# A transformer layer with routed experts on one core: the shared expert's two layers set six units apart, fewer pauses among the row sends, and half of the last normalisation brought forward

## The chip, the cores and the metric

The kernel runs on one core of a Trainium2 chip. The metric is the device time of one execution in microseconds; of several runs the median is given. In the profile PE is TensorE (matrix products), PEld its weight loads, DVE is VectorE, ACT is ScalarE, POOL is GpSimd and SP is SyncE, which here only issues transfers.

## The reference

4096 tokens of 128 numbers pass through attention (16 heads of 8), a residual sum and a layer norm without gain. The result, x below, goes through a mixture of experts, and again a residual sum and a layer norm:

```python
shared = new_gelu(xf @ Wfc_s + bfc_s) @ Wproj_s + bproj_s
logits = xf @ Wr
probs = jax.nn.softmax(logits, axis=-1)
topk_p, topk_i = jax.lax.top_k(probs, TOP_K)
topk_p = topk_p / jnp.sum(topk_p, axis=-1, keepdims=True)
...
for e in range(N_EXPERTS):
    h = new_gelu(xf @ Wfc[e] + bfc[e]) @ Wproj[e] + bproj[e]
    routed = routed + h * gate[:, e:e + 1]
...
x = _layernorm(x + _L0_ffn_ref(...), axis=-1)
```

There are eight routed experts, two per token, and one shared expert that every token passes; the hidden width is 512.

## The kernel before, in words

Attention comes first and is not changed. It leaves x for 32 tiles of 128 tokens in `x1_all`. The tokens are routed in two shares of sixteen tiles each (`SHARES`), the first share during the end of attention. All the rest is in `share_route_and_normalise`, one program for each engine, with every wait written by hand. `GROUP` is four tiles, so there are eight groups.

**Placing.** Each token has two slots, one per chosen expert, in the DRAM tensor `slots`. A slot block is 256 slots of one expert; there are 39 blocks. GpSimd sends the token rows to their slots: `Placer.send` issues one indirect transfer (L1335) for 128 rows, 64 in all. Four go out during attention, and sixty after it. After every `PAUSE_EVERY` sends GpSimd waits until all rows sent so far have landed. Sends 33 to 48 need the first slot table of the second share, sends 49 to 64 its second table (`router.place(LAST_SHARE, 0)` and `(LAST_SHARE, 1)` on VectorE).

**The shared expert.** It is cut into 32 units, i = 4 g + c: group g, and a quarter c of the hidden width. For a unit TensorE makes the first layer (`shared_fc`, three products of 128x512), ScalarE the gelu (L1625) and the high half in f16 (L1630), VectorE the low half by a subtraction (`shared_low`, L1690). A projection (`shared_proj`, thirteen products of 128x128, one tile of tokens) needs the halves of all four units of its group, and VectorE adds its result to `x1_all` (`add`, L1695, one tile). The halves live in a ring of eight units in `hid16`. TensorE's order is: the four units of group 0, then for each later group its four units, each followed by one projection of the group before. Between these steps VectorE also does the second share's routing: choice, gate, count, rank and slot tables, then the table of block experts (`make_table`) and copies of the biases (`copy_biases`).

**The blocks.** SyncE loads the first nine blocks (`FULL_BLOCKS`; they hold tokens of the first share only) as soon as sends 1 to 32 have landed, and the other thirty, in three transfers, when sends 33 to 64 have landed. For each block TensorE turns the rows, makes the first layer and, three blocks later, the projection. VectorE takes the turned rows (L1723) and cuts the hidden values into two halves (L1730, L1732), ScalarE does the gelu (L1638) and weighs the result (`weigh`, L1646) into `gated`, a ring of eight. GpSimd scatters the result to the DRAM tensor `results` (`send_result`, L1484), two sends a block.

**The end.** When all 78 result sends have landed, SyncE reads the eight groups of results back (`load_results`, L1454). For each group GpSimd adds the two results of a token (`sum_experts`, L1490), VectorE adds them to `x1_all` and finds mean and variance (`find_moments`, L1738 to L1746), GpSimd makes the inverse root (`invert_root`, L1496), VectorE the shift (`make_shift`, L1751), ScalarE the normalised rows (L1652), and SyncE writes them out (L1458).

Of the kernel before, what the change touches and what calls it, by code (L numbers as in the profile page):

```python
# [7 lines left out]
F16 = mybir.dt.float16  # L8
ACT = mybir.ActivationFunctionType
ALU = mybir.AluOpType  # L10
# [3 lines left out]
D = 128  # L14
# [871 lines left out]
EXPERTS = 8  # L886
SHARED = EXPERTS
ALL = EXPERTS + 1
HIDDEN = 512
# [467 lines left out]
def share_route_and_normalise(nc, a):  # L1357

    ctx = ExitStack()
    with ctx:  # L1360
# [24 lines left out]
        gated = sb("gated", [P, RING, 2, D])  # L1385
        passed = gated[0:1].rearrange("p n h d -> p (n h d)")[:, 0:TABLE_LEN * SETS * EXPERTS].rearrange("p (n l) -> p n l", l=SETS * EXPERTS)
        expert_f = sb("expert_f", [1, TABLE_LEN])
# [34 lines left out]
        def parts_of(g):  # L1422
# [11 lines left out]
        results_in = [sem(f"results_in{g}") for g in range(GROUPS)]  # L1434
        half_made, both_made, totals, scale2_done, shifts_made, normed, out_written = (
            sem("half_made"), sem("both_made"), sem("totals"), sem("scale2_done"), sem("shifts_made"), sem("normed"),
            sem("out_written"))
# [7 lines left out]
        @block.sync  # L1445
        def _(sp):
            slots = a["slots"].rearrange("(s p) r -> p s r", p=P)
            results = a["results"].rearrange("(p g n) d -> p g (n d)", p=P, g=GROUPS)

            def load_slots(lo, hi, landed):  # L1450
                sp.dma_start(rows_in[:, lo:hi], slots[:, lo:hi]).then_inc(landed, 16)  # L1451

            def load_results(g):
                sp.dma_start(experts(g), results[:, g]).then_inc(results_in[g], 16)  # L1454

            def write_out(g):
                sp.wait_ge(normed, GROUP * (g + 1))
                sp.dma_start(a["out"][g * GROUP * P:(g + 1) * GROUP * P].rearrange("(t p) d -> p t d", p=P), parts_of(g)[:, :, 0])\  # L1458
                  .then_inc(out_written, 16)

            copy_rows(sp, a, LAST_GROUP)
            sp.wait_ge(a["rows_placed"][0], 16 * TOP * SHARES[0][1])
            load_slots(0, FIRST, first_loaded)
            load_slots(FIRST, FULL, full_loaded)
            sp.wait_ge(a["rows_placed"][1], 16 * TOP * (TOKEN_TILES - SHARES[0][1]))
            for lo in range(FULL, SLOT_TILES, LOAD):
                load_slots(lo, min(lo + LOAD, SLOT_TILES), rest_loaded)
            for buf in range(RING):
                sp.wait_ge(sent[buf], 32 * times_sent(buf, SLOT_BLOCKS))
            for g in range(GROUPS):  # L1470
                load_results(g)
            for g in range(GROUPS):
                write_out(g)
            sp.wait_ge(out_written, 16 * GROUPS)

        @block.gpsimd
        def _(pool):
# [21 lines left out]
            for n in range(SLOT_BLOCKS):  # L1499
                send_result(n)  # L1500
            sum_experts(0)
            for g in range(GROUPS):
                if g + 1 < GROUPS:
                    sum_experts(g + 1)
                invert_root(g)

        @block.tensor
        def _(pe):
            table = {}

            def shared_fc(g, c):

                i, tiles = g * CHUNKS + c, slice(g * GROUP, (g + 1) * GROUP)
                lo, hi = FC + c * P, FC + (c + 1) * P
# [58 lines left out]
            def proj(n):  # L1573
                e = table[n]
                pe.wait_ge(hidden_low, UNITS + n + 1)
                if n < 2:
                    pe.wait_ge(added, TOKEN_TILES + n - 1)
                else:
                    pe.wait_ge(gated_made, 2 * n - 2)
# [13 lines left out]
            pe.wait_ge(a["weights_low"], 2 * ALL + 2)  # L1593
            for c in range(CHUNKS):
                shared_fc(0, c)
            pe.wait_ge(turned_taken, 1)
            group_logits(nc, pe, a, logit_ps, LAST_GROUP).then_inc(logits_ready, 1)
            for g in range(1, GROUPS):
                for c in range(CHUNKS):
                    shared_fc(g, c)  # L1600
                    shared_proj((g - 1) * GROUP + c)
                if g == 1:
                    pe.wait_ge(logits_taken, 1)
                    share_counts(nc, pe, a, LAST_SHARE, ahead_ps, total_ps).then_inc(counts_ready, 1)
            for k in range(GROUP):
                shared_proj(LAST_GROUP * GROUP + k)
            pe.wait_ge(counts_taken, 1)
# [12 lines left out]
        def _(act):  # L1620
            def shared_unit(i):
                act.wait_ge(hidden_ready, i + 1)
                if i >= 4:
                    act.wait_ge(hidden_low, i - 3)
                nc.scalar.activation(hid[:, unit_cols(i)], h_ps[:, unit_cols(i)], ACT.Gelu_apprx_tanh, scale=1.0 / UNIT,  # L1625
                                     bias=b_units[:, SHARED, i % CHUNKS:i % CHUNKS + 1]).then_inc(activated, 1)
                if i >= 8:
                    act.wait_ge(projected, GROUP * (i // CHUNKS - 1))
                act.wait_ge(activated, i + 1)
# [19 lines left out]
            def normalise(g):  # L1649
# [13 lines left out]
              .then_inc(logits_taken, 1)  # L1663
            for i in range(2, 6):
                shared_unit(i)
            share_gap(nc, act, a, LAST_SHARE)
            shared_unit(6)
            shared_unit(7)
            act.wait_ge(counts_ready, 1)
            take_share_counts(nc, a, LAST_SHARE, ahead_ps, total_ps).then_inc(counts_taken, 1)  # L1670
            for i in range(8, UNITS):
                shared_unit(i)
# [9 lines left out]
        def _(dve):  # L1682
# [3 lines left out]
            def shared_low(i):  # L1686
                dve.wait_ge(hidden_high, i + 1)
                if i >= 8:
                    dve.wait_ge(projected, GROUP * (i // CHUNKS - 1))
# [3 lines left out]
            def add(j):  # L1693
                dve.wait_ge(projected, j + 1)
                nc.vector.scalar_tensor_tensor(out=x1_all[:, j:j + 1], in0=y_ps[:, j % 2:j % 2 + 1, 0:D], scalar=1.0 / W_UNIT,  # L1695
                                               in1=x1_all[:, j:j + 1], op0=ALU.mult, op1=ALU.add).then_inc(added, 1)

# [28 lines left out]
            def halve(n):  # L1726
# [6 lines left out]
                  .then_inc(hidden_low, 1)  # L1733

            def find_moments(g):
                total = x1_all[:, g * GROUP:(g + 1) * GROUP]
                dve.wait_ge(both_made, g + 1)
                nc.vector.tensor_tensor(total, total, parts_of(g)[:, :, 0], ALU.add).then_inc(totals, 1)  # L1738
# [15 lines left out]

            shared_low(0)
            shared_low(1)
            dve.wait_ge(logits_taken, 1)
            router.pick(LAST_SHARE, 0)
            shared_low(2)
            router.pick(LAST_SHARE, 1)  # L1760
            shared_low(3)
            add(0)
            shared_low(4)
            router.gate(LAST_SHARE)
            for i in range(5, 8):
                add(i - 4)
                shared_low(i)
            dve.wait_ge(counts_taken, 1)
            router.reserve(LAST_SHARE)
            add(4)  # L1770
            shared_low(8)
            router.rank(LAST_SHARE)
            add(5)
            shared_low(9)
            router.place(LAST_SHARE, 0)
            add(6)
            shared_low(10)
            router.place(LAST_SHARE, 1)
            add(7)
            shared_low(11)  # L1780
            make_table()
            dve.wait_ge(a["units_in"], 16)
            for i in range(12, UNITS):
                add(i - 4)
                shared_low(i)
                if i in (16, 19, 22, 25, 28):
                    copy_biases((i - 16) // 3 * 8)
            for j in range(UNITS - 4, TOKEN_TILES):
                add(j)
            for n in range(SLOT_BLOCKS + FC_LAG):  # L1790
                if n < SLOT_BLOCKS:
                    take_slots(n)
                if n >= FC_LAG:
                    halve(n - FC_LAG)
            for g in range(GROUPS):
                find_moments(g)
                if g >= 1:
                    make_shift(g - 1)
            make_shift(GROUPS - 1)

# [65 lines left out]
```

## Time and profile before

| what | value |
|---|---|
| median of 3 runs | 543.66 us (542.79 to 543.91) |
| the profiled execution's own time | 543.71 us |
| its span in the profile | 542.0 us |
| TensorE, VectorE, ScalarE, GpSimd busy | 78%, 67%, 61%, 61% of the span |
| attention | to about 276 us |
| placing sends after it | 276.8 to 378.7 us |
| load of the last thirty blocks | 383.4 to 397.2 us |
| last result send | ends at 502.6 us |
| last step of VectorE on the last group | about 532.9 us |

The span runs from the first to the last instruction on the core; the time of a run is a little longer. Busy times are sums over the span, and each stretch has its own limit, so the table says little without the views by stretch and in order of time that stand below.

### The profile page before, as it was taken

What the parts mean: (1) busy time and instruction counts of PE and PEld (TensorE: products, weight loads), DVE (VectorE), ACT (ScalarE), POOL (GpSimd) and SP (SyncE); (2) the same over time, 40 slices, a digit from 0 to 9 for tenths busy, and PEclk for the clock granted to TensorE, in tenths of its full rate; (3) what the DMA queues carried; (4) which work ended last, traced back from release to release, by engine and by line L of the source; (5) the groups of instructions that cost most, each with busy time, mean ns of one, the idle gap of its engine ahead of it and who ended that gap; (6) DMA issues with size and microseconds to landing.
All of it is one profiled execution on the core that took longest, in us unless ns stands there. A gap on an engine that the chain in (4) does not pass through costs nothing. (4 is left out here: it accounts for less than half of the span.)

```text
span 542.0 us, 13730 instructions
## 1 busy us (share of the span) xinstructions
PE 420.4 (78%) x4871; PEld 279.2 (52%) x4871; DVE 362.5 (67%) x783; ACT 330.5 (61%) x624; POOL 332.1 (61%) x433
## 2 busy tenths in 40 slices
PE   5999999999999999999646678784069999996000
PEld 2444555555555555455324455684069999996000
DVE  3558888788878787886625876574027777774492
ACT  1147888787878888877155577463026767674063
POOL 5412677373747586654566674667717787877492
PEclk9999999999999999999867999998569999999555
DMA  3222553546355654311011123101931111110732
GB/s 88 80 70 78 153 149 101 142 112 167 110 169 149 167 143 132 93 45 41 16 44 45 40 52 114 46 31 45 267 94 41 45 46 38 38 30 25 286 102 77
DMA packets 63109, 50.25 MB, mean 93 GB/s; under 512 B 7338, under 2 KB 54580, under 8 KB 63044
## 3 DMA queue, kind: packets, MB, share of 16 engines
q1 hardware_dynamic: 58500, 40.91, 26.2%
q0 software_dynamic: 4544, 8.47, 4.8%
q8 instruction: 42, 0.69, 0.5%
q14 instruction: 23, 0.19, 0.1%
HBM read 24.96 MB, written 22.95 MB: 88 GB/s over the span
## 5 line engine op out<-in xcount | busy, mean ns | idle before, releaser
L553 DVE TENSOR_REDUCE row_max<-s_ps 128x2 f32<-128x512 f32 x256 | 164.8, 682 | 47.2 <-PE s_ps L684 45.2
L413 ACT ACTIVATE probs<-ring_ps 128x1024 f32<-128x1024 f32 x128 | 130.8, 1022 | 47.1 <-PE ring_ps L702 46.7
L1484 POOL DMA_INDIRECT results<-gated,rows_in x78 | 89.9, 1153 | 34.0 <-issue 23.6
L1638 ACT ACTIVATE hid<-h_ps,bias 128x256 f32<-128x256 f32 x156 | 61.1, 474 | 68.0 <-PE h_ps L1570 68.0
L1335 POOL DMA_INDIRECT slots<-rows,slot_at x64 | 68.9, 1077 | 38.8 <-DMA slots<-rows,slot_at 22.8
L684 PE MATMUL s_ps<-qk_stack 24*128 24x256 f16 x512 | 83.4, 270 | 7.5 <-DVE row_max L553 3.1
L702 PE MATMUL ring_ps<-qk_stack 26*128 26x256 f16 x512 | 83.0, 271 | 0.0
L720 PE MATMUL av_ps<-probs,v_aug 128*32 128x256 f32 x1024 | 68.5, 385 | 0.0
L684 PEld LDWEIGHTS s_ps<-qk_stack 24*128 24x128 f16 x512 | 33.9, 92 | 61.8 <-issue 32.3
L1588 PE MATMUL y_ps<-w,hid 128*128 x312 | 58.6, 222 | 0.0
L1589 PE MATMUL y_ps<-w,hid 128*128 x312 | 58.4, 221 | 0.0
L1587 PE MATMUL y_ps<-w,hid 128*128 x312 | 58.1, 222 | 0.0
L316 POOL TENSOR_SCALAR max_scaled<-row_max 128x16 f32<-128x16 f32 x32 | 6.6, 205 | 74.0 <-DVE row_max L553 73.6
L1730 DVE TENSOR_SCALAR hid<-hid 128x1024 f16<-128x1024 f32 x39 | 27.2, 699 | 34.5 <-ACT hid L1638 34.5
L1732 DVE SCALAR_TENSOR_TENSOR hid<-hid 128x1024 f16<-128x1024 f32 x39 | 47.8, 1225 | 1.3
L1568 PE MATMUL h_ps<-rows,w 128*128 128x256 f16 x156 | 43.1, 276 | 2.8 <-DVE rows L1723 2.8
L667 PE MATMUL ring_ps<-blank 128*128 128x512 f16 x155 | 44.1, 398 | 1.3 <-ACT probs L413 1.3
L1570 PE MATMUL h_ps<-rows,w 128*128 128x256 f16 x156 | 43.1, 276 | 0.0
L1569 PE MATMUL h_ps<-rows,w 128*128 128x256 f16 x156 | 43.1, 276 | 0.0
L720 PEld LDWEIGHTS av_ps<-probs,v_aug 128*32 128x32 f32 x1024 | 26.7, 109 | 24.3 <-issue 7.6
L702 PEld LDWEIGHTS ring_ps<-qk_stack 26*128 26x128 f16 x512 | 34.0, 92 | 2.2 <-issue 1.3
L1557 PE MATMUL t_ps<-ident_h,rows_in 128*128 128x128 f16 x156 | 15.1, 221 | 25.1 <-DMA rows_in<-slots 25.1
(209 smaller groups left out, 969.7 us busy)
## 6 DMA issues: line engine op xcount, KB each, us to landing
qk_stack<-qk_rows SPq DMA_DIRECT2D x64, 96.0 KB
slots<-empty_row SPq DMA_DIRECT2D x13, 390.0 KB, 5.2
qk_rows<-qk_parts SPq DMA_DIRECT2D x16, 256.0 KB, 2.6
rows<-results SPq DMA_DIRECT2D x8, 512.0 KB, 6.7
rows_in<-slots SPq DMA_DIRECT2D x3, 1300.0 KB, 11.6
w_stage<-in_w_fc SPq DMA_DIRECT2D x9, 256.0 KB, 3.2
w_stage<-in_w_proj SPq DMA_DIRECT2D x9, 256.0 KB, 3.7
x_t<-in_x_t SPq DMA_DIRECT2D x16, 128.0 KB, 2.2
```

Of the source, the lines that this page charges most:

```text
L413: nc.scalar.activation(probs[:, n % PROBS], ring(key), ACT.Exp, scale=SCORE_SCALE).then_inc(ring_emptied, 1)
L553: nc.vector.tensor_reduce(row_max[:, h], s1_ps[:, h % 2], AX_X, ALU.max, negate=True).then_inc(max_done, 1)
L684: mm = nc.tensor.matmul(s1_ps[:, h % 2, t], band_of(q_stack, b, h, TERM_ROWS)[:, t * P:(t + 1) * P], band_of(k_stack, b, h, TERM_ROWS), st ...
L702: mm = nc.tensor.matmul(ring(("pair", b.n, p))[:, n % 2, t], band_of(k_stack, b, h, rows)[:, t * P:(t + 1) * P], band_of(q_stack, b, h, ro ...
L720: mm = nc.tensor.matmul(av_ps[32 * j:32 * j + 32, r], v_aug[:, b.par, t, s * HALF + r * 4 + j], probs[:, (PAIRS * b.n + 2 * n + j // 2) % ...
L1335: nc.gpsimd.indirect_dma_start(out=a["slots"][:, :], out_offset=bass.IndirectOffsetOnAxis(ap=a["slot_at"][:, k, tile:tile + 1], axis=0), i ...
L1484: nc.gpsimd.indirect_dma_start(out=a["results"][:, :], out_offset=bass.IndirectOffsetOnAxis(ap=rows_in[:, 2 * n + half, DEST:DEST + 1].bit ...
L1587: nc.tensor.matmul(to, high, one_of(w16[:, 0], e, lo, hi), start=False, stop=False)
L1588: nc.tensor.matmul(to, high, one_of(w16[:, 1], e, lo, hi), start=False, stop=False)
L1589: mm = nc.tensor.matmul(to, low, one_of(w16[:, 0], e, lo, hi), start=False, stop=(c == CHUNKS - 1))
L1638: mm = nc.scalar.activation(hid[:, cols], h_ps[:, cols], ACT.Gelu_apprx_tanh, scale=1.0 / UNIT, bias=bias[:, n, c:c + 1])
L1732: nc.vector.scalar_tensor_tensor(out=low, in0=whole, scalar=X_UNIT, in1=high, op0=ALU.mult, op1=ALU.subtract)\
```

## The change

It has four parts. `PAUSE_EVERY` goes from 5 to 8. The shared expert's projection follows its unit by six (`SHARED_LAG`), the ring of halves holds twelve units (the last four lie in `gated`, which nothing else uses yet), a group's four projections share one buffer `y_ps[:, g % 2]`, and VectorE adds all four tiles in one instruction of 128x512; the routing steps are spread between the units in smaller pieces, and most copies of biases move into the block loop. SyncE reads the first four groups of results (`EARLY_GROUPS`) once the first 23 blocks (`EARLY_BLOCKS`: all that can hold tokens of the first share) have been sent and have landed. VectorE, not GpSimd, sums the pairs of those four groups (`sum_early`) and finds their moments right after its last block; GpSimd makes their four inverse roots after its last send, ahead of its first sum. The table of block experts is worked out in the place of late rows, so SyncE's load of the thirty blocks also waits for `table_made`.

```diff
-PAUSE_EVERY = 5
+PAUSE_EVERY = 8
+EARLY_BLOCKS = TOP * SHARES[0][1] // 2 + EXPERTS - 1
+EARLY_GROUPS = SHARES[0][1] // GROUP
...
+        UNIT_RING, SHARED_LAG, COUNT_UNIT = 12, 6, 10
...
         def unit_half(i, part):
-            return hid16[:, (i % 8 * 2 + part) * HIDDEN:(i % 8 * 2 + part + 1) * HIDDEN]
+            slot = i % UNIT_RING * 2 + part
+            home = hid16 if slot < 16 else gated_halves
+            return home[:, slot % 16 * HIDDEN:(slot % 16 + 1) * HIDDEN]
...
             sp.wait_ge(a["rows_placed"][1], 16 * TOP * (TOKEN_TILES - SHARES[0][1]))
+            sp.wait_ge(table_made, 1)
             for lo in range(FULL, SLOT_TILES, LOAD):
                 load_slots(lo, min(lo + LOAD, SLOT_TILES), rest_loaded)
             for buf in range(RING):
+                sp.wait_ge(sent[buf], 32 * times_sent(buf, EARLY_BLOCKS))
+            for g in range(EARLY_GROUPS):
+                load_results(g)
+            for buf in range(RING):
                 sp.wait_ge(sent[buf], 32 * times_sent(buf, SLOT_BLOCKS))
-            for g in range(GROUPS):
+            for g in range(EARLY_GROUPS, GROUPS):
                 load_results(g)
...
             for n in range(SLOT_BLOCKS):
                 send_result(n)
-            sum_experts(0)
-            for g in range(GROUPS):
+            for g in range(EARLY_GROUPS):
+                invert_root(g)
+            sum_experts(EARLY_GROUPS)
+            for g in range(EARLY_GROUPS, GROUPS):
                 if g + 1 < GROUPS:
                     sum_experts(g + 1)
                 invert_root(g)
...
-                g, k, to = j // GROUP, j % GROUP, y_ps[:, j % 2, 0:D]
+                g, k = j // GROUP, j % GROUP
+                to = y_ps[:, g % 2, k * D:(k + 1) * D]
                 pe.wait_ge(hidden_low, CHUNKS * (g + 1))
-                if j >= 2:
-                    pe.wait_ge(added, j - 1)
+                if g >= 2 and k == 0:
+                    pe.wait_ge(added, g - 1)
...
-            for g in range(1, GROUPS):
-                for c in range(CHUNKS):
-                    shared_fc(g, c)
-                    shared_proj((g - 1) * GROUP + c)
+            for i in range(UNITS + SHARED_LAG):
+                if i < UNITS:
+                    shared_fc(i)
...
+                if i >= SHARED_LAG:
+                    shared_proj(i - SHARED_LAG)
...
+            def sum_early(g):
+                dve.wait_ge(results_in[g], 16)
+                nc.vector.tensor_tensor(parts_of(g)[:, :, 0], parts_of(g)[:, :, 0], parts_of(g)[:, :, 1], ALU.add)\
+                  .then_inc(early_made, 1)
...
             for g in range(GROUPS):
+                if g < EARLY_GROUPS:
+                    sum_early(g)
                 find_moments(g)
-                if g >= 1:
+                if 1 <= g != EARLY_GROUPS:
                     make_shift(g - 1)
+                if g == EARLY_GROUPS - 1:
+                    make_shift(g)
             make_shift(GROUPS - 1)
```

GpSimd's sends 26 to 48 before, with the semaphores that each waits for (`rows_placed0` and `rows_placed1` are the pauses, `slots_known` the slot tables):

```order
L1335 DMA slots<-rows,slot_at 9984x130 [waits rows_placed0]
L1335 DMA slots<-rows,slot_at 9984x130 x4
L1335 DMA slots<-rows,slot_at 9984x130 [waits rows_placed0]
L1335 DMA slots<-rows,slot_at 9984x130
L1335 DMA slots<-rows,slot_at 9984x130 [waits slots_emptied1,slots_known]
L1335 DMA slots<-rows,slot_at 9984x130 x2
L1335 DMA slots<-rows,slot_at 9984x130 [waits rows_placed1]
L1335 DMA slots<-rows,slot_at 9984x130 x4
L1335 DMA slots<-rows,slot_at 9984x130 [waits rows_placed1]
L1335 DMA slots<-rows,slot_at 9984x130 x4
L1335 DMA slots<-rows,slot_at 9984x130 [waits rows_placed1]
L1335 DMA slots<-rows,slot_at 9984x130 x2
```

Sends 25 to 48 in the change:

```order
L1337 DMA slots<-rows,slot_at 9984x130 [waits rows_placed0]
L1337 DMA slots<-rows,slot_at 9984x130 x7
L1337 DMA slots<-rows,slot_at 9984x130 [waits slots_emptied1,slots_known,rows_placed0]
L1337 DMA slots<-rows,slot_at 9984x130 x7
L1337 DMA slots<-rows,slot_at 9984x130 [waits rows_placed1]
L1337 DMA slots<-rows,slot_at 9984x130 x7
```

A pause now stands ahead of every eighth send, and the pause after send 32, the last of the first share, falls together with the wait for the second share's first slot table.

VectorE's order around that slot table (`slot_at`, L1288 before) in the shared stage, before; the first subtraction here is that of unit 8:

```order
L1690 SCALAR_TENSOR_TENSOR hid<-hid 128x512 [waits projected,hidden_high]
L1263 TENSOR_TENSOR base<-up_to,in_tile 128x128
L1264 TENSOR_TENSOR base<-base 128x128 [waits routed]
L1265 TENSOR_TENSOR rank<-ahead_of,base 128x128 [waits routed]
L1272 TENSOR_TENSOR over<-rank,end 128x128 [waits routed]
L1273 TENSOR_TENSOR over<-over,delta 128x128 [waits routed]
L1274 TENSOR_TENSOR rank<-rank,over 128x128 [waits routed]
L1695 SCALAR_TENSOR_TENSOR x_all<-y_ps,x_all 128x128 [waits projected,routed]
L1690 SCALAR_TENSOR_TENSOR hid<-hid 128x512 [waits projected,hidden_high]
L1286 TENSOR_TENSOR over<-rank,hot 128x128
L1287 TENSOR_REDUCE first<-over 128x16 [waits routed]
L1288 CAST slot_at<-first 128x16 [waits routed]
```

In the change, from the subtraction of unit 16 on (`slot_at` is L1290, the subtraction L1704, the sum of four tiles L1710):

```order
L1704 SCALAR_TENSOR_TENSOR hid<-hid 128x512 [waits projected,hidden_high,routed]
L1274 TENSOR_TENSOR over<-rank,end 128x128
L1275 TENSOR_TENSOR over<-over,delta 128x128 [waits routed]
L1276 TENSOR_TENSOR rank<-rank,over 128x128 [waits routed]
L1704 SCALAR_TENSOR_TENSOR hid<-hid 128x512 [waits projected,hidden_high,routed]
L1710 SCALAR_TENSOR_TENSOR x_all<-y_ps,x_all 128x512 [waits projected]
L1704 SCALAR_TENSOR_TENSOR hid<-hid 128x512 [waits projected,hidden_high]
L1288 TENSOR_TENSOR over<-rank,hot 128x128
L1289 TENSOR_REDUCE first<-over 128x16 [waits routed]
L1290 CAST slot_at<-first 128x16 [waits routed]
```

Before, the first table follows the subtraction of unit 9; in the change it follows that of unit 18, and the sums are one of 128x512 for a group.

VectorE's order after its last block before, first group:

```order
L1732 SCALAR_TENSOR_TENSOR hid<-hid 128x1024 [waits hidden_high]
L1738 TENSOR_TENSOR x_all<-x_all,rows 128x512 [waits both_made]
L1741 BN_STATS stats<-x_all 128x6 [waits totals]
L1741 BN_STATS stats<-x_all 128x6 x3
L1744 BN_AGGR mean_var<-stats 128x2 [waits totals]
L1744 BN_AGGR mean_var<-stats 128x2 x3
L1746 TENSOR_SCALAR var_eps<-mean_var 128x4 [waits totals]
L1738 TENSOR_TENSOR x_all<-x_all,rows 128x512 [waits both_made]
```

The same place in the change, from the last step of group 0 on (L1752 is the pair sum, L1761 the addition to `x1_all`, L1774 the shift); group 0 has the same instructions ahead of these, right after the last block:

```order
L1769 TENSOR_SCALAR var_eps<-mean_var 128x4 [waits totals]
L1752 TENSOR_TENSOR rows<-rows 128x4x128 [waits results_in1]
L1761 TENSOR_TENSOR x_all<-x_all,rows 128x512 [waits early_made]
L1764 BN_STATS stats<-x_all 128x6 [waits totals]
L1764 BN_STATS stats<-x_all 128x6 x3
L1767 BN_AGGR mean_var<-stats 128x2 [waits totals]
L1767 BN_AGGR mean_var<-stats 128x2 x3
L1769 TENSOR_SCALAR var_eps<-mean_var 128x4 [waits totals]
L1774 SCALAR_TENSOR_TENSOR shift<-mean_var,rstd 128x4 [waits scale2_done]
L1752 TENSOR_TENSOR rows<-rows 128x4x128 [waits results_in2]
```

Before, the first instruction after the last block is the addition of group 0 (L1738), which waits for GpSimd's sum (`both_made`); now two pair sums and two additions come ahead of the first wait for an inverse root (`scale2_done`).

## Rows read from the trace of the kernel before

**Rows 1.** The page's part 4: share of the span by engine and line.

```profile
POOL slots L1335 10%; POOL results L1484 9%; DMA slots<-rows,slot_at 5%; DMA rows_in<-slots 3%; DVE stats L1741 1%; DVE x_all L1738 1%; DVE var_eps L1746 1%; DMA rows<-results 1%; DVE mean_var L1744 1%; SPq L1451 1%; ACT rows L1652 1%; DMA results<-gated,rows_in 0%; POOL rows L1490 0%; POOLq L1484 0%; PE h_ps L1570 0%
```

**Rows 2.** Busy time by engine in stretches, columns in its first line.

```profile
core 0: us, PE busy (x) PEld busy (x) DVE busy (x) ACT busy (x) POOL busy (x), PEclk, DMA share, GB/s
350.00:377.00 27.00, 19.73 (x262) 18.16 (x260) 17.67 (x23) 15.50 (x44) 18.57 (x16) 0.97 0.12 39
377.00:397.00 20.00, 0.00 (x0) 0.00 (x0) 0.00 (x0) 0.00 (x0) 13.17 (x14) 0.50 0.88 246
397.00:500.00 103.00, 99.61 (x1350) 93.73 (x1350) 69.74 (x92) 66.53 (x190) 76.11 (x64) 0.97 0.11 36
```

**Rows 3.** Groups by line, GpSimd, 276 to 379 us: busy, mean ns, idle time, releasers.

```profile
L1335 POOL DMA_INDIRECT slots<-rows,slot_at x60 | 64.8, 1080 | 37.7 <-DMA slots<-rows,slot_at 22.8 <-issue 14.9
```

**Rows 4.** Order of time, GpSimd: start us, us, what, [idle before <- releaser].

```profile
287.17 0.96 POOL L1335 DMA_INDIRECT slots<-rows,slot_at  x1 [1.65 <-DMA slots<-rows,slot_at]
...
314.74 1.29 POOL L1335 DMA_INDIRECT slots<-rows,slot_at  x1 [0.30 <-issue]
...
321.92 0.96 POOL L1335 DMA_INDIRECT slots<-rows,slot_at  x1 [0.30 <-issue]
...
330.50 0.95 POOL L1335 DMA_INDIRECT slots<-rows,slot_at  x1 [5.04 <-DMA slots<-rows,slot_at]
...
377.71 0.96 POOL L1335 DMA_INDIRECT slots<-rows,slot_at  x1 [0.31 <-issue]
```

**Rows 5.** Chain of waits, 376 to 412 us: start us, us, what.

```profile
377.71 2.52 DMA slots<-rows,slot_at
...
383.39 13.77 DMA rows_in<-slots
```

**Rows 6.** Order of time, VectorE, shared stage.

```profile
305.94 0.17 DVE L1288 CAST slot_at<-first 128x16 uint32<-128x16 f32 x1
...
314.52 0.68 DVE L1690 SCALAR_TENSOR_TENSOR hid<-hid 128x512 f16<-128x512 f32 x1
```

**Rows 7.** Order of time, TensorE, shared stage: first instructions of four steps.

```profile
290.07 0.63 PE L1517 MATMUL h_ps<-x,w 128*128 128x512 f16 x1
...
292.74 0.63 PE L1517 MATMUL h_ps<-x,w 128*128 128x512 f16 x1
...
299.15 0.23 PE L1528 MATMUL y_ps<-b,pick 128*128 128x128 f16 x1 [1.63 <-DVE hid L1690]
...
300.53 0.22 PE L1528 MATMUL y_ps<-b,pick 128*128 128x128 f16 x1
```

**Rows 8.** Order of time, VectorE, end of the block loop and after it.

```profile
494.04 1.23 DVE L1732 SCALAR_TENSOR_TENSOR hid<-hid 128x1024 f16<-128x1024 f32 x1
509.04 1.79 DVE L1738 TENSOR_TENSOR x_all<-x_all,rows 128x512 f32<-128x512 f32 x1 [13.77 <-POOL rows L1490]
...
512.27 0.69 DVE L1738 TENSOR_TENSOR x_all<-x_all,rows 128x512 f32<-128x512 f32 x1
512.99 0.87 DVE L1741 BATCH_NORM_STATS2 stats<-x_all 128x6 f32<-128x128 f32 x4
513.89 0.38 DVE L1744 BATCH_NORM_AGGREGATE mean_var<-stats 128x2 f32<-128x6 f32 x4
...
531.35 0.17 DVE L1746 TENSOR_SCALAR var_eps<-mean_var 128x4 f32<-128x4 f32 x1
```

**Rows 9.** Order of time, GpSimd, end of the block loop and after it.

```profile
501.61 0.98 POOL L1484 DMA_INDIRECT results<-gated,rows_in  x1 [0.30 <-issue]
507.75 2.54 POOL L1490 TENSOR_TENSOR rows<-rows 128x512 f32<-128x512 f32 x2 [5.16 <-DMA rows<-results]
...
531.67 1.01 POOL L1496 TENSOR_TENSOR rstd<-var_eps,minus_half 128x4 f32<-128x4 f32 x1 [0.79 <-DVE var_eps L1746]
```

**Rows 10.** Groups by line, GpSimd, 404 to 495 us.

```profile
L1484 POOL DMA_INDIRECT results<-gated,rows_in x60 | 72.2, 1203 | 28.5 <-issue 18.1 <-ACT gated L1646 10.4
```

**Rows 11.** Groups by line, GpSimd, 495 to 503 us.

```profile
L1484 POOL DMA_INDIRECT results<-gated,rows_in x6 | 5.9, 982 | 1.8 <-issue 1.8
```

More of the change, by code:

```diff
@@ L1663, in _ @@
               .then_inc(logits_taken, 1)
-            for i in range(2, 6):
+            for i in range(2, COUNT_UNIT - 1):
                 shared_unit(i)
             share_gap(nc, act, a, LAST_SHARE)
-            shared_unit(6)
-            shared_unit(7)
+            shared_unit(COUNT_UNIT - 1)
+            shared_unit(COUNT_UNIT)
             act.wait_ge(counts_ready, 1)
             take_share_counts(nc, a, LAST_SHARE, ahead_ps, total_ps).then_inc(counts_taken, 1)
-            for i in range(8, UNITS):
+            for i in range(COUNT_UNIT + 1, UNITS):
                 shared_unit(i)
@@ L1687, in shared_low, with add @@
                 dve.wait_ge(hidden_high, i + 1)
[L1688 to L1689 removed]
+                if i >= UNIT_RING:
+                    dve.wait_ge(projected, GROUP * (i // CHUNKS - 2))
                 nc.vector.scalar_tensor_tensor(out=unit_half(i, 1), in0=hid[:, unit_cols(i)], scalar=X_UNIT, in1=unit_half(i, 0),
                                                op0=ALU.mult, op1=ALU.subtract).then_inc(hidden_low, 1)
[L1693 to L1696, printed above, removed]
+            def add(g):
+                dve.wait_ge(projected, GROUP * (g + 1))
+                total = x1_all[:, g * GROUP:(g + 1) * GROUP].rearrange("p t d -> p (t d)")
+                nc.vector.scalar_tensor_tensor(out=total, in0=y_ps[:, g % 2], scalar=1.0 / W_UNIT, in1=total, op0=ALU.mult,
+                                               op1=ALU.add).then_inc(added, 1)
             def make_table():
@@ L1756, in _ @@
             shared_low(1)
+            shared_low(2)
             dve.wait_ge(logits_taken, 1)
-            router.pick(LAST_SHARE, 0)
-            shared_low(2)
-            router.pick(LAST_SHARE, 1)
+            router.find(LAST_SHARE, 0)
             shared_low(3)
+            router.mark(LAST_SHARE)
+            shared_low(4)
+            router.settle(LAST_SHARE, 0)
+            router.find(LAST_SHARE, 1)
+            shared_low(5)
+            router.mark(LAST_SHARE)
+            shared_low(6)
@@ L1762, in _ @@
+            router.settle(LAST_SHARE, 1)
+            shared_low(7)
+            shared_low(8)
+            shared_low(9)
             add(0)
-            shared_low(4)
+            shared_low(10)
             router.gate(LAST_SHARE)
-            for i in range(5, 8):
-                add(i - 4)
-                shared_low(i)
[L1768 to L1781, printed above, removed]
-            dve.wait_ge(a["units_in"], 16)
[L1783 to L1789, printed above, removed]
+            shared_low(11)
@@ new lines, in _ @@
+            dve.wait_ge(counts_taken, 1)
+            router.tally(LAST_SHARE)
+            shared_low(12)
+            router.claim(LAST_SHARE)
+            shared_low(13)
+            add(1)
+            shared_low(14)
+            router.offset(LAST_SHARE)
+            shared_low(15)
+            router.order(LAST_SHARE)
+            shared_low(16)
+            router.jump(LAST_SHARE)
+            shared_low(17)
+            add(2)
+            shared_low(18)
+            router.place(LAST_SHARE, 0)
@@ L1790, in _ @@
+            shared_low(19)
+            router.place(LAST_SHARE, 1)
+            shared_low(20)
+            shared_low(21)
+            add(3)
+            make_table()
+            for i in range(22, UNITS):
+                shared_low(i)
+                if i % CHUNKS == 1:
+                    add(i // CHUNKS - 2)
+            dve.wait_ge(a["units_in"], 16)
+            copy_biases(0)
+            add(GROUPS - 2)
+            copy_biases(8)
+            add(GROUPS - 1)
             for n in range(SLOT_BLOCKS + FC_LAG):
@@ L1792, in _ @@
                     take_slots(n)
+                if n % 8 == 4 and n + 12 < SLOT_BLOCKS:
+                    copy_biases(n + 12)
                 if n >= FC_LAG:
```

35 lines of the change are left out of this document (19 added, 16 removed).

## The prediction

> **What bounds the kernel now.** I began with the chain that ended last. Its largest pieces belong to GpSimd: the sends that place token rows in the expert slots, and the sends of results [rows 1]. TensorE's products hardly appear in it, so a faster TensorE is worth nothing by itself. The view by stretches says where each engine has nothing to do: from 377 to 397 us TensorE, VectorE and ScalarE are all at 0.00 while the DMA engines are busy at 0.88; from 397 to 500 TensorE is busy 99.61 of 103 us [rows 2]. So the end is set by three things in a row. First the sixty placing sends, which start at about 276 us and end at 378.7 (377.71 + 0.96) [rows 4]. Then one landing of 2.52 and a load of 13.77 us [rows 5], which brings the last thirty blocks. Then those blocks and the end: last result sent at 502.6 (501.61 + 0.98), first result back and summed on GpSimd from 507.75 [rows 9], and VectorE's eight groups from 509.04 to 531.52 (531.35 + 0.17) [rows 8]. What the change gains must be gained in the sends or behind the blocks.
>
> The sum is made against the profiled execution's own time, 543.71 us for a span of 542.0; it lies 0.05 above the median of the runs, 543.66.
>
> **The placing sends (pause at every eighth instead of every fifth).** The sixty sends after the attention stage are busy 64.8 us and idle 37.7: 22.8 in twelve waits for landed rows, 14.9 in plain gaps of 0.30 [rows 3]. One of the twelve took 5.04, the one that met the load of the first nine blocks [rows 4]; the other eleven make (22.8 - 5.04) / 11 = 1.61. With a pause after sends 8, 16, ..., 56 there are seven ahead of the last send, 11.3 us; five become plain gaps, 1.5. Gain: 22.8 - 11.3 - 1.5 = **10.0 us**, if no pause meets the load. The load now starts with the pause after send 32, and the next pause comes eight sends, over 10 us, later, so I take it as clear. If it still costs 5.04, the gain is 6.6.
>
> **The shared stage (lag six, ring of twelve).** In the old order TensorE needs the last unit of a group right after making it, and stands still for it: 1.63 us before one first projection [rows 7]. A step (one unit and one projection) takes 1.38 us at TensorE's full clock of 2.4 GHz (299.15 to 300.53) and 2.67 at 1.2 GHz (290.07 to 292.74) [rows 7]. With six units between them the steps can follow at about 1.38: 26 steps are 36 us from about 285, and with six last projections and ScalarE's table loads the stage should end near 330. I cost this at 0 on the path: TensorE then waits longer for the last load instead. Its cover is the idle stretch of 20 us, and nine blocks at 3.4 us (103 us for thirty [rows 2]) end near 361, well before the load lands. The same holds for the eight wide sums in place of 32 narrow ones and for the bias copies moved into the loop: eight copies of 128x4, at about 0.17 each (the 128x4 instruction of [rows 8]), are 1.4 us in a loop where VectorE is idle 33 of 103 us [rows 2].
>
> The denser stage does touch the sends. A send that starts while VectorE subtracts (0.68 from 314.52 [rows 6]) took 1.29 instead of 0.96 [rows 4]. The mean of the sixty is 1.080 [rows 3]; in the block loop, where VectorE holds longer instructions, it is 1.203 [rows 10]; with VectorE idle 0.982 [rows 11]. About thirty sends fall in the denser stage. The bounds are (1.203 - 1.080) x 30 = 3.7 lost and, since the nine blocks now end before the last dozen sends, (1.080 - 0.96) x 12 = 1.4 won; I take **1.5 us lost**, nearer the first because VectorE's share of that stage rises.
>
> **Four groups ahead of the last results.** Their slots lie in the first 23 blocks, so their results can be read back while the other sixteen blocks run. VectorE is free from 495.27 (494.04 + 1.23) and stood idle 13.77 us there [rows 8]. On the old clock it now does per early group a pair sum (0.69, taken from the addition of the same shape), the addition 0.69, statistics 0.87 and 0.38, the last step 0.17 [rows 8]: 2.8 us. Two groups are done at 500.9. Then it must wait for the first inverse root, which is queued on GpSimd behind all sends. Six sends now meet VectorE at work: 6 x (1.203 - 0.982) = 1.3 [rows 10, 11], so they end at 503.9; root 1.01 [rows 9] and shift 0.17 give 505.1; the other two early groups 5.8, 510.9; the fourth root 1.01, 511.9; GpSimd's sum of group 4, 1.27 [rows 9], 513.2. Its data, read from 505, is there. Before, the first group took 3.23 (509.04 to 512.27) and the seven others 19.25 together, 2.75 each [rows 8]. Four late groups: 3.23 + 3 x 2.75 = 11.5, so 524.7 instead of 531.5: **6.8 us gained**. What follows, ScalarE's last results and the write, stays. Without the meeting of sends and VectorE it would be 8.1; with all six sends as long as the one of 1.29 [rows 4], 2.0 instead of 1.3, it would be 6.1.
>
> Against this part stands a rule of the Trainium skill ("SBUF — State Buffer", Who interferes with whom): a VectorE instruction with two SBUF inputs contends with a GpSimd instruction that reads SBUF, and the second to start blocks fully until the first is done. By it the four two-input instructions of the first two early groups could hold up the last sends by 4 x 0.69 = 2.8 us instead of 1.3, and the time would be 529.9; the send of 1.29 above agrees in kind.
>
> **The sum.** 543.7 - 10.0 + 1.5 - 6.8 = **528.4 us**. The best ends together: 10.0 + 1.4 + 8.1 = 19.5 gained, 524.2. The worst: 6.6 - 3.7 + 6.1 = 9.0, 534.7.
>
> **Rivals.** (1) *Slot numbers come late.* The second share's first slot table now stands behind unit 18; before it was written at 305.94 [rows 6] and wanted at 321.92 [rows 4]. Two fewer pauses by then, at 1.31 each over a gap, and half the loss above make it wanted at about 320. At 1.38 a step it is there near 311; at 1.2 GHz for the whole way, 13 x 2.67 from about 285, it comes at 321 or later, with table loads on ScalarE up to 325. That gives 530 to 533.4. Against it: the clock was back at 2.4 GHz by 299 already [rows 7]. (2) *The sends give back more*: the pause at the load keeps its 5.04 and the contention is at its bound: 528.4 + 3.4 + 2.2 = 534.0. For it speaks that a load of over a megabyte does hold landings up. (3) *The early groups start no earlier*, because their results come back late: only 8.5 gained, 535.2. Against it: block 23 is sent some sixteen blocks, over 45 us, before they are wanted. (4) *Less contention than now*, the last sends alone: about 525. (5) *Slower.* Eight transfers outstanding land later than five: if each of the seven waits takes the 5.04 of the one that met traffic, 7 x 4.74 = 33.2 replace 22.8 - 3.6 = 19.2, 14.0 lost; with 1.5 lost and 6.8 gained, 552.4. It turns slower once a wait is above (19.2 - 1.5 + 6.8) / 7 + 0.30 = 3.8 us. Against it: eleven of twelve were near 1.6, which is one landing less the send, and the result sends run with no pauses at all. (6) *No change*: both gains fall to the bounds and one is eaten by a wait I don't see.
>
> **How the numbers follow.** The forecast case (525.5 to 531.5) 0.60; (1) 0.10; (2) 0.12; (3) 0.04; (4) 0.08; (5) 0.04; (6) 0.02. The range from 524.0 to 534.5 takes in the forecast, (1), (2) and (4), down to the best ends, and leaves out (3), (5), (6) and a little beside them. A measurement of this kernel can tell about 0.2%, 1.1 us, from no change: faster 0.94, same 0.02, slower 0.04.
>
> **What would show it.** Right: the last placing send ends near 370; no 5 us pause; the shared stage ends near 330 and the nine blocks near 361; TensorE stands idle longer than before, until about 389; VectorE works on two groups before GpSimd's last send and then waits for a root; four groups, not eight, after the last load, VectorE's last step near 516. Wrong: a placing send waiting for the slot table, pauses well above 1.6, the thirty blocks taking more than the 105 us from 397 to 502.6, or TensorE busy until the last load lands, which would make the shared stage part of the path.

## The result, and the profile after

The change takes 526.22 us (523.15 to 535.06 over ten runs) against 542.28 for the kernel before (539.45 to 544.84, ten runs): a ratio of 0.970, 95% interval 0.9665 to 0.9735. Runs more than 1.5% above the fastest of their kernel, as the one of 535.06, are left out of this and every ratio below. The forecast was 528.4, in a range of 524.0 to 534.5. The profiled execution of the change took 529.19 us, for a span of 527.4.

The two profiles do not begin their last stage at the same time, though attention is the same code. The stage begins with a small memset on GpSimd: at 276.08 us before, at 277.70 after, and between 275.4 and 282.6 in the profiles of all kernels here. So I compare from that point: to the end of the span it is 265.9 us before and 249.7 after, 16.2 less, where the medians differ by 16.1.

The sixty placing sends after attention, GpSimd's groups by line, 277 to 374 us, of after (busy us, mean ns of one, idle time before and what ended it):

```profile
L1337 POOL DMA_INDIRECT slots<-rows,slot_at x60 | 66.2, 1103 | 28.5 <-issue 16.4 <-DMA slots<-rows,slot_at 9.8 <-ACT gated L1660 2.3
```

Against [rows 3] the idle time falls by 9.2 us and the busy time grows by 1.4, so 7.8 are gained. The mean of a send is longer; that is what the change pays. GpSimd in order of time, after, placing sends and then the end of the result sends:

```profile
292.82 1.37 POOL L1337 DMA_INDIRECT slots<-rows,slot_at  x1 [0.30 <-issue]
294.50 0.96 POOL L1337 DMA_INDIRECT slots<-rows,slot_at  x1 [0.30 <-issue]
...
322.72 0.96 POOL L1337 DMA_INDIRECT slots<-rows,slot_at  x1 [1.61 <-DMA slots<-rows,slot_at]
...
334.90 0.96 POOL L1337 DMA_INDIRECT slots<-rows,slot_at  x1 [1.60 <-DMA slots<-rows,slot_at]
...
361.72 1.96 POOL L1337 DMA_INDIRECT slots<-rows,slot_at  x1 [2.29 <-ACT gated L1660]
...
371.55 0.96 POOL L1337 DMA_INDIRECT slots<-rows,slot_at  x1 [0.30 <-issue]
...
491.39 0.98 POOL L1496 DMA_INDIRECT results<-gated,rows_in  x1 [0.30 <-issue]
492.68 1.25 POOL L1496 DMA_INDIRECT results<-gated,rows_in  x1 [0.30 <-issue]
...
495.52 0.98 POOL L1496 DMA_INDIRECT results<-gated,rows_in  x1 [0.31 <-issue]
496.50 2.07 POOL L1508 TENSOR_TENSOR rstd<-var_eps,minus_half 128x4 f32<-128x4 f32 x2
```

The pause at 334.90, the one nearest to the load of the first nine blocks, is a plain 1.60; the 5.04 of [rows 4] is gone. Six pauses took 1.58 to 1.75. The seventh, at 361.72, shows 2.29 and names ScalarE's `gated`. The program has no such wait there: after every eighth send it waits for landed rows, and the name is only the event that came last by the profile. The chain of waits, 330 to 395 us, takes this name at its word:

```profile
361.25 0.37 ACT gated L1660
361.72 1.96 POOL slots L1337
...
371.55 2.41 DMA slots<-rows,slot_at
373.98 0.36 SPq L1458
374.38 2.62 SPq L1458
377.05 13.79 DMA rows_in<-slots
390.88 0.61 PE t_ps L1573 x4
```

Behind 361.72 it is the same chain as [rows 5]: last send, landing, load, restart of TensorE. Ahead of it the chain steps over to ScalarE and then TensorE, which is why the page's shares look so unlike [rows 1]:

```profile
PE h_ps L1584 3%; PE y_ps L1604 3%; PE h_ps L1586 3%; PE h_ps L1585 3%; PE y_ps L1603 3%; PE y_ps L1605 3%; DMA rows_in<-slots 3%; PE t_ps L1573 2%; ACT hid L1639 1%; POOL slots L1337 1%; DVE stats L1764 1%; DVE x_all L1761 1%; PE y_ps L1598 1%; PE y_ps L1550 1%; PE y_ps L1549 1%
```

The placing sends seem to have fallen from 10% of the chain to 1%. They have not left the path, as the run without pauses will show (e6). One falsely named releaser is enough to move a chain to another engine. The view by stretches, with the columns of [rows 2], shows the bound better:

```profile
360.00:372.00 12.00, 0.95 (x16) 0.78 (x15) 2.11 (x3) 1.49 (x5) 8.15 (x8) 0.73 0.13 44
372.00:389.00 17.00, 0.00 (x0) 0.00 (x0) 0.00 (x0) 0.00 (x0) 11.42 (x13) 0.50 0.94 258
389.00:492.00 103.00, 99.49 (x1350) 93.63 (x1350) 73.91 (x119) 66.58 (x190) 75.78 (x64) 0.96 0.19 61
```

From 361 us TensorE has nothing to do while GpSimd still sends. Its first product of the last thirty blocks, before and then after, shows the wait ahead of it:

```profile
397.22 0.61 PE L1557 MATMUL t_ps<-ident_h,rows_in 128*128 128x128 f16 x4 [25.10 <-DMA rows_in<-slots]
```

```profile
390.88 0.61 PE L1573 MATMUL t_ps<-ident_h,rows_in 128*128 128x128 f16 x4 [29.93 <-DMA rows_in<-slots]
```

The thirty blocks take what they took: 98.05 us from the restart to VectorE's last halving before, 98.00 after (390.88 to 488.88). VectorE in order of time, end of the block loop and after it, after:

```profile
487.66 1.22 DVE L1747 SCALAR_TENSOR_TENSOR hid<-hid 128x1024 f16<-128x1024 f32 x1
488.80 0.71 DVE L1752 TENSOR_TENSOR rows<-rows 128x512 f32<-128x512 f32 x1
...
492.38 0.69 DVE L1761 TENSOR_TENSOR x_all<-x_all,rows 128x512 f32<-128x512 f32 x1
...
494.43 0.17 DVE L1769 TENSOR_SCALAR var_eps<-mean_var 128x4 f32<-128x4 f32 x1
497.62 0.16 DVE L1774 SCALAR_TENSOR_TENSOR shift<-mean_var,rstd 128x4 f32<-128x4 f32 x1 [3.02 <-POOL rstd L1508]
...
505.96 1.73 DVE L1761 TENSOR_TENSOR x_all<-x_all,rows 128x512 f32<-128x512 f32 x1
...
516.83 0.17 DVE L1769 TENSOR_SCALAR var_eps<-mean_var 128x4 f32<-128x4 f32 x1
```

Where [rows 8] has 13.77 us of idle time, VectorE now does two groups at once, waits 3.02 for the first root, does two more, and begins group 4 at 505.96. From its last halving to the last group's `var_eps` it is 28.12 us (488.88 to 517.00), before 36.25 (495.27 to 531.52): 8.1 gained. With the 7.8 above that is 15.9 of the 16.2.

### The profile page after: what moved, and what is told of

Its sections match the earlier page's. It is cut to its first block and busy times, and to the rows that moved or that the text cites. A ratio compares the mean times of both kernels' runs of the same rounds, so it can differ in the third digit from the quotient of the medians.

```text
span 527.4 us, 13680 instructions
## 1 busy us (share of the span) xinstructions
PE 422.1 (80%) x4871; PEld 280.2 (53%) x4871; DVE 359.4 (68%) x763; ACT 329.0 (62%) x624; POOL 327.6 (62%) x429
## 5 line engine op out<-in xcount | busy, mean ns | idle before, releaser
L1337 POOL DMA_INDIRECT slots<-rows,slot_at x64 | 70.3, 1098 | 29.6 <-issue 17.3
L684 PEld LDWEIGHTS s_ps<-qk_stack 24*128 24x128 f16 x512 | 33.8, 92 | 61.8 <-issue 32.4
L1745 DVE TENSOR_SCALAR hid<-hid 128x1024 f16<-128x1024 f32 x39 | 27.4, 702 | 33.9 <-ACT hid L1652 33.7
L1738 DVE COPY rows<-t_ps 128x512 f16<-128x512 f16 x39 | 16.2, 417 | 28.7 <-PE t_ps L1573 28.7
```

The source lines that it names most:

```text
L684: mm = nc.tensor.matmul(s1_ps[:, h % 2, t], band_of(q_stack, b, h, TERM_ROWS)[:, t * P:(t + 1) * P], band_of(k_stack, b, h, TERM_ROWS), st ...
L1337: nc.gpsimd.indirect_dma_start(out=a["slots"][:, :], out_offset=bass.IndirectOffsetOnAxis(ap=a["slot_at"][:, k, tile:tile + 1], axis=0), i ...
```

## The experiments

The theory is the prediction's: fewer pauses and the early groups each bring their own gain, and the new shared stage brings none, since TensorE only waits longer. Its rivals: the shared stage is what makes room for one of the other parts; the pauses hold back traffic that would land later without them; the denser stage gives much of the gain back through the sends. All ratios are to the kernel before on the same chip, from five rounds, with the 95% interval. Every kernel here computes the whole result.

**The parts alone.** e1 is the kernel before with this edit:

```diff
-PAUSE_EVERY = 5
+PAUSE_EVERY = 8
```

> The kernel before with a pause after every eighth send instead of every fifth, and nothing else. Theory (the pauses are on the path, the shared stage is not): the sixty placing sends lose 9 to 10 us of idle time (28.5 instead of 37.7 in the changed kernel) and gain nothing back, since the shared stage stays as thin as it was; 9 to 10 us faster than the kernel before, ratio 0.982 to 0.984. Rival (pauses alone do nothing, the shared stage must be quicker for the gain): under 3 us.

534.84 us, 0.9852 (0.9805 to 0.9900), 8.0 us gained, a little less than expected. The sixty sends are busy 63.0 and idle 28.3, and in this profile the last of them ends 91.4 us after the stage's start, 11.2 sooner than before: one pair of profiles and the medians can differ by some us.

e2 is the kernel before with SyncE's early loads, `sum_early` and the four early groups, at five sends a pause and with the old shared stage.

```diff
+            for g in range(EARLY_GROUPS):
+                load_results(g)
...
+            for g in range(EARLY_GROUPS):
+                invert_root(g)
+            sum_experts(EARLY_GROUPS)
...
+                if g < EARLY_GROUPS:
+                    sum_early(g)
```

> The kernel before with only the first four groups' results read back early and normalised ahead. Theory (VectorE's idle time behind its last block is worth two groups and the pair sums): 7 to 8.5 us faster than the kernel before, ratio 0.984 to 0.987, with the last placing send where it was. Rival (the early work collides with the last sends and gives half of it back): 3 to 5 us.

535.38 us, 0.9880 (0.9841 to 0.9919), 6.5 us gained, a little under what was expected. In its trace the stretch behind the last halving is 28.1 us, so there the whole 8.1 is gained. From the stage's start its profile is 9.2 us shorter than before (256.7 against 265.9), the other 1.1 in shorter sends; why the medians differ by less I could not place.

e3 has both of these edits and the old shared stage.

> The kernel before with the eight-send pause and the early groups, the shared stage as it was. Theory (the shared stage's new order costs or gives next to nothing on the path): as fast as the whole change or up to 1.5 us faster, ratio to the kernel before 0.966 to 0.971. Rival (the shared stage's order carries part of the gain): 5 us or more slower than the whole change, ratio 0.979 or above.

525.68 us, 0.9706 (0.9661 to 0.9751): as fast as the whole change without a line of its new shared stage. From the stage's start its profile is even 4.9 us shorter than that of the change (244.8 against 249.7), since its sends are busy 61.8 us and not 66.2. The parts add (8.0 + 6.5 against 16.0), so neither makes room for the other.

e4 is the change with no early groups, e5 also with the old pauses.

```diff
-EARLY_GROUPS = SHARES[0][1] // GROUP
+EARLY_GROUPS = 0
...
-PAUSE_EVERY = 8
+PAUSE_EVERY = 5
```

> The whole change without the early groups: all eight are read back after the last send and summed by GpSimd. Theory (the end and the placing add up): 7.5 to 8.5 us faster than the kernel before, ratio 0.984 to 0.987. Rival (the shared stage gives time of its own): 12 us or more faster, ratio 0.978 or below.

> The shared stage's new order alone: pause after every fifth send, no early groups. Theory (the stage is covered by the placing sends and touches only their length): within 2 us of the kernel before, ratio 0.997 to 1.004; in the profile TensorE's idle stretch ahead of the last load grows by 10 us or more, and the mean placing send is 0.02 to 0.05 us longer. Rival (the stage is on the path): 5 us or more faster.

e4: 533.31 us, 0.9865 (0.9813 to 0.9917), no better than e1. e5, the shared stage alone: 545.76 us, 1.0041 (0.9999 to 1.0082), nothing gained and up to 0.8% lost. TensorE waits 38.2 us for the last load, where it waited 25.1: it is earlier with its work, and nobody can use the 13 us. The longer sends expected of e5 do not show in this one pair (mean 1.070 against 1.080). Over four profiles each they do: the old stage has 1.080, 1.050, 1.046 and 1.030 (before, e1, e2, e3), mean 1.052; the new one 1.103, 1.063, 1.070 and 1.096 (after, e4, e5, e7), mean 1.083. The difference over sixty sends is 1.9 us. Single profiles scatter about it: with a pause at every eighth send, the last send ends 91.4 and 90.1 us after the stage's start in the old stage (e1, e3), and 94.8, 91.4 and 94.4 in the new one (after, e4, e7).

**No pauses.** e6 is the change with

```diff
-PAUSE_EVERY = 8
+PAUSE_EVERY = 64
```

> The whole change with a pause only behind the 64th send. Theory (a pause costs one landing, 1.6 - 0.3 = 1.3 us, and guards nothing in time): seven pauses gone, 9.2 us, less up to 2 of contention, since the last sends now meet the nine blocks: 7 to 9 us faster than the whole change, ratio to the kernel before 0.953 to 0.957. Rival (many transfers outstanding land later, and make sends or the load slower): no faster than the whole change, with sends of over 1.3 us on average or a landing of the last one above 5 us.

517.6 us, 0.9537 (0.9472 to 0.9601), some 9 us faster than the change. GpSimd's group of the sixty sends, and the chain behind the last of them, of e6:

```profile
L1337 POOL DMA_INDIRECT slots<-rows,slot_at x60 | 65.0, 1084 | 18.6 <-issue 18.6
```

```profile
359.06 2.28 DMA slots<-rows,slot_at
361.35 0.36 SPq L1458
361.76 2.78 SPq L1458
364.58 13.73 DMA rows_in<-slots
```

All idle time is now the gap of 0.30 between two sends. The last landing takes 2.28 us and the load 13.73, no more than in [rows 5]. So in time the pauses guarded nothing here, and rival (5) of the prediction, which made landings dearer with more transfers outstanding, falls: for eight by the pauses of 1.58 to 1.75 in the change, for sixty by this run. It also shows that the placing sends were on the path in the change.

**The wait for the root.** In the change VectorE's shift of the first early group stands ahead of the third group's sum in its queue and holds it for the 3.02 us seen above. e7 puts the four early shifts behind the fourth group's moments:

```diff
-                if 1 <= g != EARLY_GROUPS:
-                    make_shift(g - 1)
-                if g == EARLY_GROUPS - 1:
-                    make_shift(g)
+                if g > EARLY_GROUPS:
+                    make_shift(g - 1)
+                if g == EARLY_GROUPS - 1:
+                    for early in range(EARLY_GROUPS):
+                        make_shift(early)
```

> The whole change with the four early shifts of VectorE behind the moments of group 3 instead of one behind each group. Theory (in the changed kernel VectorE stands 3.0 us behind group 1, waiting for a root that is queued behind the last sends, and that wait is on the path): 2.5 to 3 us faster than the whole change, ratio to the kernel before 0.963 to 0.967, the addition of group 4 starting 3 us sooner after the last block. Rival (the end is set by the late results' way back, not by VectorE): the addition of group 4 starts no sooner, under 1 us.

523.93 us, 0.9616 (0.9565 to 0.9668). VectorE in order of time, e7; the last halving ends at 489.79:

```profile
498.26 0.69 DVE L1752 TENSOR_TENSOR rows<-rows 128x512 f32<-128x512 f32 x1
...
501.02 0.17 DVE L1769 TENSOR_SCALAR var_eps<-mean_var 128x4 f32<-128x4 f32 x1
501.10 0.30 DVE L1774 SCALAR_TENSOR_TENSOR shift<-mean_var,rstd 128x4 f32<-128x4 f32 x3
502.38 0.17 DVE L1774 SCALAR_TENSOR_TENSOR shift<-mean_var,rstd 128x4 f32<-128x4 f32 x1 [0.98 <-POOL rstd L1508]
504.28 1.78 DVE L1761 TENSOR_TENSOR x_all<-x_all,rows 128x512 f32<-128x512 f32 x1 [1.73 <-POOL rows L1502]
```

Four groups run through, three shifts find their roots made, and group 4 begins 14.5 us after the last halving; in the change it was 17.1. So 2.6 us are gained there, a little under the 3 expected, as group 4 now waits 1.73 us for GpSimd's sum. By its ratio e7 is some 4.6 us faster than the change, but the two were measured in different rounds, and only the 2.6 is seen in the trace.

**The two together, and on the old shared stage.** e8 is e6 and e7 in one; e10 is the same kernel once more, on one chip with e9, which is the kernel before with no pauses, the early groups and late shifts, and so keeps the old shared stage.

> The two edits before together: a pause only behind the 64th send, and the early shifts late. Theory: they lie on different pieces of the path and add up, 10 to 12 us faster than the whole change, ratio to the kernel before 0.947 to 0.952. Rival (each uncovers the same next limit): no faster than the better of the two by 1 us.

> The pause only behind the 64th send, the early groups and the late shifts, but the shared stage in its old order. Theory (the new stage's order only lengthens sends: 32 instead of 25 of the sixty start while a subtraction is under way, about 0.25 us each): 1 to 3 us faster than the same kernel with the new stage, TensorE's wait ahead of the last load 1 to 6 us. Rival (with the pauses gone the old stage ends too late and becomes part of the path): 2 us or more slower than with the new stage, no wait of TensorE left ahead of the last load.

> The two edits together with the new stage once more, beside the run above on the same chip. Both theories: 28 to 31 us faster than the kernel before, ratio 0.942 to 0.949; TensorE's wait ahead of the last load near 20 us.

e8: 514.01 us, 0.9442 (0.9393 to 0.9490), somewhat better than expected. e10: 515.54 us, 0.9512 (0.9458 to 0.9567), somewhat worse; the same kernel stands 0.7% apart between the two chips, which is how far one ratio here can be trusted. e9: **510.36 us** (509.72 to 510.93), 0.9393 (0.9351 to 0.9435), the fastest version. It beats e10 by 5 us on the same chip, more than the 1 to 3 that I expected (against e8's ratio it is under 3, and from the stage's start the profiles of e9 and e10 differ by 4.0). The sixty sends of e9 and then of e10:

```profile
L1337 POOL DMA_INDIRECT slots<-rows,slot_at x60 | 61.3, 1022 | 18.6 <-issue 18.6
```

```profile
L1337 POOL DMA_INDIRECT slots<-rows,slot_at x60 | 66.0, 1100 | 18.6 <-issue 18.6
```

Here is most of the difference: 4.7 us in the length of the sends, with the same gaps. And TensorE, order of time, e9, is ready just in time for the load:

```profile
375.65 0.40 PE L1565 MATMUL t_ps<-ident_h,rows_in 128*128 128x128 f16 x4 [3.05 <-DMA rows_in<-slots]
```

It waits 3.05 us, where e10 waits 20.3. The old order of the shared stage still has 3 us to spare, so even here the new one has nothing to give.

**Why the sends lengthen.** I set the start of each of the sixty sends beside VectorE's steps on hidden values (hid from hid, gated from hid: the subtractions, and in the block loop also the scaling of 128x1024 ahead of each, L1745 in the change). Sends that start while one is under way are longer on average:

| kernel | starts during one | mean us | other starts | mean us |
|---|---|---|---|---|
| before | 25 | 1.24 | 35 | 0.97 |
| after | 32 | 1.22 | 28 | 0.97 |
| e9 | 21 | 1.11 | 39 | 0.98 |
| e10 | 34 | 1.21 | 26 | 0.96 |

Three sends of the change in a row, and the subtractions that they meet:

```profile
328.23 1.07 POOL L1337 DMA_INDIRECT slots<-rows,slot_at  x1 [0.30 <-issue]
329.60 1.07 POOL L1337 DMA_INDIRECT slots<-rows,slot_at  x1 [0.30 <-issue]
330.98 1.07 POOL L1337 DMA_INDIRECT slots<-rows,slot_at  x1 [0.30 <-issue]
```

```profile
327.78 0.69 DVE L1704 SCALAR_TENSOR_TENSOR hid<-hid 128x512 f16<-128x512 f32 x1 [0.68 <-ACT hid L1644]
...
329.15 0.69 DVE L1704 SCALAR_TENSOR_TENSOR hid<-hid 128x512 f16<-128x512 f32 x1
330.52 0.69 DVE L1704 SCALAR_TENSOR_TENSOR hid<-hid 128x512 f16<-128x512 f32 x1 [0.68 <-PE y_ps L1550]
```

Each send starts 0.24 us before the subtraction's end (328.47 for the first) and itself ends 0.83 us after it, where a free send takes 0.96 in all. This holds for nearly every such send in the twelve profiles, however much of the instruction is left beyond 0.13 us: the send grows by what is left, less 0.13. Summed over the sixty sends, what is left less 0.13 comes to 8.1 us in e10 and 3.3 in e9, and the difference of 4.8 is that of the two groups above, 4.7.

The new stage packs the subtractions closer, so more sends meet one, and with more of it left. This is worked out from the traces and was not tried by itself: no run changed the subtractions alone.

## Why the prediction came out as it did

- **Placing sends.** Idle time 9.2 us less, 10.0 predicted; one of the seven pauses was 2.29 and one 1.75 in place of 1.61. Busy time 1.4 more, 1.5 predicted. That this agrees so well is partly luck: against the kernel before, e4 with the same sends and the same stage is 1.0 less and e7 0.9 more. One bound was also miscounted: behind the nine blocks, with my own 361 and 370, there is room for seven free sends and not for twelve, and seven there were. The last send ends 94.8 us after the stage's start, 102.6 before. e1 and e4 give the part by itself, e6 that with no pauses only the gaps of 0.30 are left.
- **Shared stage at 0 on the path.** Right for TensorE: its wait grew from 25.1 to 29.93, and e3 does without the new stage at the same time. The stage ended at about 333.4 on the time scale of before (335.0 less the later start of 1.6), three us later than I wrote, and TensorE's last product of the nine blocks at 359.3 (360.95 less 1.6), where I wrote 361. That this part as a whole is a small loss, through the sends, is the likelier reading of e5, whose interval just touches no change; e9 against e10 shows it clearly once the pauses are gone.
- **Slot numbers.** Rival (1) did not come: the table was written at 311.35 and wanted at 322.72, and the send there had its usual pause.
- **The tail.** The sequence was as predicted, two groups, a wait for the root, two groups, then group 4; but the gain was 8.1 and not 6.8. The term that was mis-sized is the meeting of the last sends with VectorE. I took 6 x (1.203 - 0.982) = 1.3 us, by the price of the block loop. From the last halving to the last send's end it was 7.32 before and 7.62 after: 0.3. One of the last six sends took 1.25, the one at 492.68, which began inside the addition of 492.38; the others 0.98 to 1.01. VectorE's statistics fill nearly half of a group's time, and the 32 sends that began beside statistics in the twelve profiles took at most 0.99. From the last send to the end of `var_eps` I had 20.8, and it was 20.5.
- **The rule of the Trainium skill** ("SBUF — State Buffer", Who interferes with whom), by which the second to start waits until the first is done, was priced at 2.8 us for these meetings: four two-input instructions, each holding a send for its whole length. The traces agree that the send that comes second is held until the instruction is done: the one at 492.68 had 0.39 of the addition ahead of it, ended 0.86 after it and grew by 0.27. What failed is the count, since only one of the last six sends began with more than 0.16 left. And the traces don't show the reverse: VectorE hardly waits for a send that came first, as the sum begun 0.01 after the send of 488.79 took 0.71 and not 0.69.

So 528.4 against 526.2: the placing part was over by 0.7 us and the tail under by 1.3, which partly cancel. Most of the rest is the base: the sum started from 543.7, and the kernel before came out at 542.28 over ten runs.

## What to carry to other kernels

A wait that one engine makes for its own transfers has to earn its place: take it out and look at the landings before sizing it better. Work made faster in front of a wait for another engine was worth nothing here, and less than nothing where it held up the engine that is waited for; ask for each part of a change what it does to the slowest queue. In an in-order queue, put the instruction that waits for another engine behind all the work that is ready.

## What the runs showed of the hardware

- Sixty indirect sends of 128 rows in a row, with no wait among them, land as fast as with a pause after every five: 2.28 us against 2.52 for the last one.
- A send on GpSimd that starts while VectorE is in a subtraction, in the one-input scaling of 128x1024 or in a sum of 128x512 of which both inputs lie in SBUF is held until that instruction is done. Of 614 such sends in the twelve profiles (the instruction under way for at least 0.06 us, at least 0.15 us of it left) all but seven ended 0.82 to 0.87 us after it; those seven ended 1.05 after it. A free send takes 0.96 in all (placing) or 0.98 (results). Beside the sums that read PSUM (`x_all` from `y_ps`) a send kept its 0.96, in 21 cases.
- Only the send is held, and only when it comes second. 41 sends that began less than 0.05 us after such an instruction, with 0.72 us or more of it left, took 0.95 to 0.99, and a subtraction of 128x512 that began during a send took 0.69 us, as without one.
- Sends can fall into step with such instructions: the three above start 1.37 and 1.38 us apart beside subtractions 1.37 apart, since a held send ends 0.83 us after the instruction and the next one follows 0.30 later. With no pauses 34 of 60 sends start inside a subtraction or a scaling in the new stage and 21 in the old one; how much of that the step makes is not shown.
- The start of the last stage, after code that no kernel here changes, lies anywhere from 275.4 to 282.6 us. Comparing from there takes out much of the difference between single profiles: for e8 and e10, the same kernel, the spans are 4.1 us apart and the stretches from there 1.3.
